# One core, graph layer and expert layer: tables moved ahead of a jump, preparation of weights split in three, dead blocks without a wait

## The chip, the core and the metric

The kernel runs on one core of a Trainium2 chip. The core has a matrix engine (TensorE, PE in the profile, its weight loads PEld), three engines for element-wise work (VectorE = DVE, ScalarE = ACT, GpSimd = POOL), a queue engine that only issues transfers (SyncE = SP), and 16 DMA engines that all queues share. Engines run their own instruction streams and meet at semaphores. The metric is the device time of one execution in microseconds (us). The kernel before takes 1512.19 us, the median of 3 runs (1511.35 to 1514.44).

## The reference

6250 nodes with 256 features, 200000 edges sorted by target.

```python
h   = layernorm(x)
msg = h[src] + relvectors[edge_type]           # 200000 edges
red = segment_sum(msg, dst)                    # 6250 sums
x   = x + gru_cell(red, h)                     # r, z, n gates, 256 wide
y   = layernorm(x)
mask = top-2 of (y @ Wg + bg) over 8 experts
x   = x + sum over chosen experts e of (gelu(y @ W1[e] + b1[e]) @ W2[e] + b2[e])   # hidden 512
```

## The kernel before

**Preparation (to about 85 us).** The node rows are normalised and written to a table `h_table` in DRAM as two halves of 16 bits. The edges lie in groups of 512; PE turns source, type and target numbers (12 banks), and then the six blocks of the gate weights `w_ih` and `w_hh` and the rows of biases (L1650 to L1665). ACT copies each turned weight block as its high part (`out_weights`, L816), VectorE subtracts to get the low part (`small_weights`, L1101 to L1124). VectorE checks that the edges fit the fast plan and puts the number of violations in `flag`; once flag may be read, each engine loads it into a register and jumps (`paths`, L572): `fast()`, or `general()` for inputs that do not fit. Only `fast()` runs here.

**The loop (about 85 to 1152 us).** `fast()` is a list of half steps h, written by a planner and unrolled. The first 230 rows of groups (the head) are summed by PE as counts against the table held on chip (`head_burst` and `head_piece`; VectorE makes the one-hot operands in `head_build`, L1217, and ACT moves the counts, L860). The tail is gathered from DRAM: POOL issues one indirect transfer per 128 edges (L742), eight to a step n of two half steps, and PE multiplies what landed with one-hot targets (`sums(n)`, L1680). VectorE adds the sums (`add_sums`, L1182). In half steps 3 to 18 VectorE also takes the maximum of one of 16 blocks of expert weights (`weight_max`, L1364), into one buffer `raw`: SP loads the next block only once the maximum of the last is taken (L671, L674). From half step 16 on, 25 tiles of 250 nodes go through the gate network, the second norm, the choice of experts and the numbering of rows (`number`, L1360), and POOL scatters their rows to `expert_rows` (L751). When the last tile's turn comes, SP loads all expert weights, 8 MB (L695).

**The expert part (1152 us to the end).** After the loop each engine leaves its path with a second jump. VectorE then makes the tables (`tables`, L1548): how many blocks of 256 rows each expert has, where each block begins, and which expert it belongs to; 19 small instructions in a chain, the last of which raises `tab_ready`. SP waits for that, for the scatters and for the stores of the nodes, and loads block after block (L719) at an address read from the table (`value_load`, L718). PE turns a block (`turn`, L1947), ACT and VectorE split it into high and low parts (`high_rows` L974, `low_rows` L1602), PE runs two layers (L1967, L1980), VectorE scales (`give`, L1617), and POOL adds the rows to the output with two indirect transfers a block (L796). There are always 56 blocks; those past the last live one hold padding only (dead blocks), and their rows are left out by the bounds check. Since a node can be in blocks of two experts, POOL waits before a block until the blocks of earlier experts have landed; `first_blocks` (L1576) makes the numbers to wait for, and for a dead block b the number is b.

Of the kernel before, what the change touches and what calls it, by code (L numbers as in the profile page):

```python
# [15 lines left out]
ALU = mybir.AluOpType  # L16
# [70 lines left out]
TB = 256  # L87
# [4 lines left out]
WJOBS = 16  # L92

# [244 lines left out]
def gnn_ffn_kernel(nc, x, src, dst, etype, rel, w_ih, w_hh, b_ih, b_hh, Wg, bg, W1, b1, W2, b2,  # L338
# [6 lines left out]
    with ExitStack() as ctx:  # L345
# [62 lines left out]
        with ExitStack() as third:  # L408
# [17 lines left out]
            brow = late("brow", [1, 8, BLOCKS])  # L426
# [171 lines left out]
        def _(sp):  # L598
# [110 lines left out]

            sp.wait_ge(tab_ready, 1)  # L710
# [93 lines left out]
        def _(act):  # L804
# [8 lines left out]
            def out_weights(q):  # L813
                act.wait_ge(s_tr, 3 * RT + q + 1)
                w, m = (wih_h, whh_h)[q // 3], q % 3
                nc.scalar.activation(w[:, :, m * 256:(m + 1) * 256],  # L816
                                     P[(6, 7, 2, 3, 4, 5)[q]][:, :].rearrange("p (k m) -> p k m", k=KT), ACT.Copy).then_inc(s_tr_out, 1)
# [103 lines left out]
            def fast():  # L921
                act.wait_ge(s_small, 1)
                move_counts(0)
                for h in range(ENDS):
                    n, s = divmod(h, 2)
                    for i in stage_of(h, 2):
                        bias_hn(i)
# [23 lines left out]
            def general():  # L951
                act.wait_ge(s_small, 1)
# [17 lines left out]
            def high_rows(b):  # L970
# [3 lines left out]
                nc.scalar.activation(xh[:, b % 2, :, :].rearrange("p k t -> p (k t)"), P[5][:, :], ACT.Copy).then_inc(xh_ready, 1)  # L974
# [25 lines left out]
        def _(dve):  # L1000
# [62 lines left out]
            def bases():  # L1063
# [25 lines left out]
                nc.vector.tensor_copy(flag[:, :], P[0][0:1, 0:1])  # L1089
# [3 lines left out]
            def targets():  # L1093
                for r in range(RT):
                    g = min(128, GROUPS - r * 128)
                    dve.wait_ge(s_tr, 2 * RT + r + 1)
# [3 lines left out]
            def small_weights():  # L1100
                dve.wait_ge(s_rel, 16)  # L1101
                link(nc.vector.tensor_scalar(rel_rest, rel_raw, UP, None, ALU.mult))
                for part in range(PARTS):
                    link(nc.vector.tensor_copy(rels[0:R, part, :], rel_rest))
                    if part + 1 < PARTS:
                        link(nc.vector.tensor_tensor(rel_rest, rel_rest, rels[0:R, part, :], ALU.subtract))
                dve.wait_ge(s_weights, 16 * 5)
# [7 lines left out]
                dve.wait_ge(s_tr_out, 2 * RT + 6)  # L1115
                for q in range(6):
                    (low_w, high_w), m = ((wih_l, wih_h), (whh_l, whh_h))[q // 3], q % 3
                    nc.vector.tensor_tensor(low_w[:, :, m * 256:(m + 1) * 256],
                                            P[(6, 7, 2, 3, 4, 5)[q]][:, :].rearrange("p (k m) -> p k m", k=KT),
                                            high_w[:, :, m * 256:(m + 1) * 256], ALU.subtract)  # L1120
# [4 lines left out]
                dve.wait_ge(s_zero, 1)  # L1125
                dve.wait_ge(s_groups, 16 * (len(ZONES) + 1))
# [27 lines left out]
            nc.vector.memset(ok[:, :], 0.0).then_inc(s_flag, 1)  # L1154
# [28 lines left out]

            def head_keys():
# [4 lines left out]
                for first, end, k, aw, size, c in zone_batches():  # L1189
                    ins = nc.vector.tensor_copy(group_f[0:size, c], group_i[0:size, c])  # L1190
                ins.then_inc(s_groups, 1)
# [207 lines left out]

            before_paths = count[0]  # L1400

            def fast():
# [3 lines left out]
                small_weights()  # L1406
                head_keys()
                for h in range(ENDS):
# [49 lines left out]
                    if h == WJOBS + 5:  # L1458
                        weight_scales()

            def general():
                count[0] = before_paths
                small_weights()
# [24 lines left out]
                for b in range(BANDS):  # L1488
# [43 lines left out]
                    for _, tiles, windows in runs:  # L1532
                        if windows * WIN > T * tiles:
                            link(nc.vector.memset(acc[:, :, at + T * tiles:at + windows * WIN], 0.0))
                        at += windows * WIN

            paths(dve, fast, general)

            late = [0]

            def after(ins):
                late[0] += 1
                ins.then_inc(late_chain, 1)
                dve.wait_ge(late_chain, late[0])

            def tables():
                first, lower, blocks = rowc[0:1, 0:NE], rowc[0:1, NE:NE + NE * NE], rowc[0:1, NE + NE * NE:NROWC]
                lower = lower.rearrange("p (a b) -> p a b", a=NE)  # L1548
                dve.wait_ge(slots_ready, TILES)
                n_e, n_b, cum = nb[:, 0:NE], nb[:, NE:2 * NE], nb[:, 2 * NE:3 * NE]  # L1550
                wide = len_[:, 0:NE, :]
                after(nc.vector.tensor_tensor(n_e, carry[0:1, :], first, ALU.subtract))
                after(nc.vector.tensor_scalar_add(nb_i[:, 0:NE], n_e, float(TB - 1)))
                after(nc.vector.tensor_scalar(nb_i[:, NE:2 * NE], nb_i[:, 0:NE], 8, None, ALU.logical_shift_right))
                after(nc.vector.tensor_copy(n_b, nb_i[:, NE:2 * NE]))
                after(nc.vector.tensor_tensor(wide, lower, n_b.unsqueeze(1).to_broadcast([1, NE, NE]), ALU.mult))
                after(nc.vector.tensor_reduce(cum, wide, AX, ALU.add))
                shape = [1, BLOCKS, NE]
                after(nc.vector.tensor_tensor(le[:, :, :], cum.unsqueeze(1).to_broadcast(shape), blocks.unsqueeze(2).to_broadcast(shape), ALU.is_le))
                of, before, past, rest, row, which = [brow[:, n, :] for n in range(6)]  # L1560
                step = nb[:, 3 * NE:4 * NE]
                nc.vector.memset(step, 0.0)
# [456 lines left out]
```

## Time and profile before

| | |
|---|---|
| median of 3 runs | 1512.19 us |
| profiled execution | 1510.94 us, its span 1508.6 us |
| PE busy | 1272.0 us, 84% of the span |
| DVE, ACT, POOL busy | 65%, 47%, 65% |
| mean granted clock of PE | 0.921 of full |

The profiled execution has 2.3 us outside its span. It is 1.25 us under the median of the runs. Parts of the page show busy shares in 40 slices of 37.7 us; where an engine waits and for whom is read from the timeline and from the groups of waits. A time in a row is counted from the start of the span.

### The profile page before, as it was taken

The page shows a single profiled execution, that of the slowest core. Times are in us where ns is not written, and L with a number is a line of the kernel's source. Part 1 is how long each engine was busy: PE and PEld are TensorE (multiplying, and loading weights), DVE is VectorE, ACT ScalarE, POOL GpSimd, SP SyncE. Part 2 cuts the span into 40 slices and gives each one's busy share as a digit, 9 for nine tenths or more (in the row PEclk, how much of TensorE's full clock was granted, in tenths as well). Part 3 has the DMA queues.
Part 4 walks back from the last instruction along what each step waited for, and adds up shares of the span by engine and source line. Part 5 has one row for each costly group of instructions (what it writes and reads, how often), then busy time and mean ns, then how long its engine had stood idle before and what let it go on. Part 6 is the DMA issues. An engine that isn't in the chain of part 4 may idle for free. (4 is left out here: it accounts for less than half of the span.)

```text
span 1508.6 us, 35899 instructions
## 1 busy us (share of the span) xinstructions
PE 1272.0 (84%) x12781; PEld 1043.0 (69%) x12781; DVE 982.7 (65%) x2766; ACT 713.0 (47%) x1465; POOL 984.3 (65%) x868
## 2 busy tenths in 40 slices
PE   1258898999999989999999988787871999999995
PEld 1235576767777767666777777676771899999994
DVE  7856655766777666787788877776564555555552
ACT  6524344554555434444444433333231676776773
POOL 2077775777777777777777777777742355555554
PEclk9559999999999999999999999898975899999998
DMA  9586634544555444554554444444437455555551
GB/s 291 174 210 199 187 105 113 137 138 140 142 145 143 126 127 132 140 143 143 143 143 141 144 132 116 119 117 117 112 80 275 101 90 93 93 88 93 93 89 25
DMA packets 131973, 201.49 MB, mean 134 GB/s; under 512 B 28358, under 2 KB 99551, under 8 KB 130643
## 3 DMA queue, kind: packets, MB, share of 16 engines
q0 software_dynamic: 60032, 110.76, 31.0%
q1 hardware_dynamic: 71763, 88.35, 20.1%
q8 instruction: 111, 1.82, 0.5%
q14 instruction: 67, 0.55, 0.1%
HBM read 152.08 MB, written 51.10 MB: 135 GB/s over the span
## 5 line engine op out<-in xcount | busy, mean ns | idle before, releaser
L742 POOL DMA_INDIRECT ring<-h_table,idx x648 | 673.8, 1040 | 270.6 <-issue 211.8
L1753 PE MATMUL P<-hs,amat 128*126 128x512 f16 (+2 forms) x1470 | 380.6, 391 | 0.0
L860 ACT ACTIVATE amat<-P 128x300 f16<-128x300 f32 (+2 forms) x436 | 183.0, 470 | 246.7 <-PE P L1740 244.4
L796 POOL DMA_INDIRECT out_dram<-yo,xrows x112 | 177.4, 1584 | 165.4 <-DVE yo L1617 111.0
L1753 PEld LDWEIGHTS P<-hs,amat 128*126 128x126 f16 (+2 forms) x1470 | 173.0, 132 | 81.2 <-issue 6.3
L1735 PE MATMUL P<-cone,lone 128*128 128x294 f16 (+5 forms) x920 | 179.2, 297 | 41.4 <-ACT amat L860 30.1
L1608 DVE SCALAR_TENSOR_TENSOR gl<-gT,scales,gh 128x512 f16<-128x512 f32 x112 | 84.7, 757 | 140.0 <-ACT gh L987 140.0
L751 POOL DMA_INDIRECT expert_rows<-xrow,slots x100 | 123.7, 1237 | 64.0 <-DVE slots L1360 35.0
L1217 DVE TENSOR_TENSOR cone<-src_t,twice 128x1176 f16<-128x1176 f16 (+5 forms) x230 | 165.1, 718 | 0.0
L1967 PE MATMUL P<-xh,w_all 128*128 128x256 f16 x896 | 158.1, 275 | 0.0
L1980 PE MATMUL P<-w_all,gh 128*128 x896 | 149.8, 273 | 0.7 <-DVE gl L1608 0.7
L1735 PEld LDWEIGHTS P<-cone,lone 128*128 128x128 f16 x920 | 79.3, 101 | 96.7 <-ACT amat L860 45.0
L983 ACT ACTIVATE gT<-P,b1cur,scales 128x256 f32<-128x256 f32 x224 | 113.3, 555 | 44.4 <-PE P L1967 44.4
L1967 PE MATMUL P<-xl,w_all 128*128 128x256 f16 x448 | 123.2, 275 | 0.0
L1980 PE MATMUL P<-w_all,gl 128*128 x448 | 122.1, 273 | 0.0
L1217 DVE TENSOR_TENSOR lone<-slo,twice 128x512 f16<-128x512 f16 x230 | 96.1, 418 | 32.4 <-PE P L1735 32.3
L863 ACT ACTIVATE amat<-P 128x500 f16<-128x500 f32 (+2 forms) x106 | 53.6, 511 | 120.4 <-PE P L1740 110.0
L1680 PE MATMUL P<-onehot,ring 128*128 128x48 f16 x2592 | 87.7, 189 | 23.6 <-DMA ring<-h_table,idx 23.5
L1787 PE MATMUL P<-h_h,whh_h 128*128 128x250 f32 x300 | 93.6, 312 | 6.2 <-DVE h_l L1282 6.1
L1680 PEld LDWEIGHTS P<-onehot,ring 128*128 128x128 f16 x2592 | 80.7, 100 | 25.4 <-DMA ring<-h_table,idx 25.4
L1967 PEld LDWEIGHTS P<-xh,w_all 128*128 x896 | 88.5, 99 | 10.5 <-issue 0.2
L1980 PEld LDWEIGHTS P<-w_all,gh 128*128 128x128 f16 x896 | 87.7, 98 | 11.1 <-issue 0.9
(244 smaller groups left out, 2663.9 us busy)
## 6 DMA issues: line engine op xcount, KB each, us to landing
raw<-in_L_ffn_W_dram SPq DMA_DIRECT2D x32, 512.0 KB
xrows<-expert_rows SPq DMA_DIRECT2D x56, 257.0 KB, 3.3
ring<-h_table,idx POOLq DMA_INDIRECT x648
w_parts<-parts SPq DMA_DIRECT2D x16, 512.0 KB, 7.7
w_all<-w_parts SPq DMA_DIRECT2D x8, 1024.0 KB, 15.5
h_in<-h_table SPq DMA_DIRECT2D x25, 250.0 KB
x<-in_x_dram SPq DMA_DIRECT2D x25, 250.0 KB
out_dram<-x SPq DMA_DIRECT2D x25, 250.0 KB
```

The costliest lines, as they stand in the source:

```text
L742: nc.gpsimd.indirect_dma_start(out=ring[:, r, j, :], out_offset=None, in_=h_dram, in_offset=bass.IndirectOffsetOnAxis(ap=idx[:, slot, g * ...
L751: nc.gpsimd.indirect_dma_start(out=xs_dram, out_offset=bass.IndirectOffsetOnAxis(ap=slots[:, i % 2, c * 2 + j:c * 2 + j + 1], axis=0), in_ ...
L796: nc.gpsimd.indirect_dma_start(out=out, out_offset=bass.IndirectOffsetOnAxis(ap=xrows[:, b % XR, j, D:D + 1].bitcast(I32), axis=0), in_=yo ...
L860: nc.scalar.activation(amat[:, b % 2, :, s * aw:(s + 1) * aw], bank[:, 0:HIS * aw].rearrange("p (h w) -> p h w", w=aw), ACT.Copy).then_inc ...
L983: ins = nc.scalar.activation(gT[:, b % 2, s, :], P[2 + p % 3][:, (s % 2) * TB:(s % 2 + 1) * TB], ACT.Gelu, bias=b1cur[:, b % 2, s:s + 1], ...
L1217: return nc.vector.tensor_tensor(chunk_pairs(buf, row, size), of.unsqueeze(2).to_broadcast(shape), nums.unsqueeze(1).to_broadcast(shape), ...
L1680: ins = nc.tensor.matmul(to, ring[:, r * STEP_G + g, j, at:at + 128], targets_full(k, g * GC + j), start=False, stop=(g == STEP_G - 1 and ...
L1735: nc.tensor.matmul(counts_of(g, aw)[:, 0:HI * aw], src_of[:, m, :, t], dst_of[:, m, :, t], start=(n == 0), stop=(n == k - 1)).then_inc(a_u ...
L1753: nc.tensor.matmul(both, amat[:, b % 2, hi, 0:used], hs[:, hi, :], start=(hi == 0), stop=False)
L1787: ins = nc.tensor.matmul(to, a[:, k, row + m * 128:row + (m + 1) * 128], b[:, k, :], start=(n == 0), stop=(n == len(ops) - 1))
L1967: ins = nc.tensor.matmul(to, weights(b, a * WCH + k * H + s * 128, 128), v[:, b % 2, k, :], start=(n == 0), stop=(n == len(ops) - 1))
L1980: ins = nc.tensor.matmul(to, a[:, b % 2, s, j * 128:(j + 1) * 128], weights(b, (2 + w) * WCH + s * D, D), start=(n == 0), stop=(n == len(o ...
```

## The change

1. PE turns weight blocks 0 and 1 and the biases ahead of the check for violations, blocks 2 to 5 where all six stood; ACT copies accordingly.
2. `flag` counts as known when it is written (L1089 of before), not after the targets are copied.
3. `small_weights` is split: ahead of the loop VectorE makes the relation vectors, low parts 2, 3, 4 and the group numbers; low parts 0, 1, 5, the router weights and the biases come at the end of half step 1. PE and ACT wait for them at half step 3.
4. `tables()` is called at the end of `fast()` and `general()`, ahead of the jump.
5. SP reads the addresses of blocks 0 and 1 before it waits for scatters and stores.
6. Block b is turned into bank 5 or 1 in turn, not always bank 5, and so waits for the split of block b-2, not b-1.
7. `first_blocks` gives dead blocks the number of live blocks to wait for, where it was b; five instructions become two.

```diff
             def out_weights(q):
-                act.wait_ge(s_tr, 3 * RT + q + 1)
+                act.wait_ge(s_tr, (2 if q < 2 else 3) * RT + q + 1)
...
-                nc.vector.tensor_copy(flag[:, :], P[0][0:1, 0:1])
+                nc.vector.tensor_copy(flag[:, :], P[0][0:1, 0:1]).then_inc(s_flag, 1)
...
+            def low_gates(jobs):
+                for q in jobs:
+                    dve.wait_ge(s_tr_out, 2 * RT + q + 1)
+                    (low_w, high_w), m = ((wih_l, wih_h), (whh_l, whh_h))[q // 3], q % 3
+                    ins = nc.vector.tensor_tensor(low_w[:, :, m * 256:(m + 1) * 256],
+                                                  P[GATE_BANKS[q]][:, :].rearrange("p (k m) -> p k m", k=KT),
+                                                  high_w[:, :, m * 256:(m + 1) * 256], ALU.subtract)
+                ins.then_inc(s_small, 1)
...
             def fast():
...
                 build(0)
-                small_weights()
+                small_relations()
+                low_gates((2, 3, 4))
+                group_numbers()
                 head_keys()
...
+                    if h == 1:
+                        low_gates((0, 1, 5))
+                        small_weights()
...
+                tables()
...
             sp.wait_ge(tab_ready, 1)
+            rows_at = [block_row(b) for b in range(2)]
             for n in range(2):
                 sp.wait_ge(scattered[n], 64 * ((TILES + 1 - n) // 2))
...
-                at = sp.value_load(tab[0:1, b:b + 1], min_val=0, max_val=NE * RS)
+                at = rows_at[b] if b < 2 else block_row(b)
...
             def turn(b):
                 pe.wait_ge(x_in[b % XR], 16 * (b // XR + 1))
-                if b:
-                    pe.wait_ge(xl_ready, b)
+                if b >= 2:
+                    pe.wait_ge(xl_ready, b - 1)
...
-                        ins = nc.tensor.transpose(P[5][:, at:at + 128], xrows[:, b % XR, j, k * 128:(k + 1) * 128], ident[:, :])
+                        ins = nc.tensor.transpose(P[5 - 4 * (b % 2)][:, at:at + 128], xrows[:, b % XR, j, k * 128:(k + 1) * 128], ident[:, :])
...
-                after(nc.vector.tensor_tensor(dead, dead, blocks, ALU.mult))
-                after(nc.vector.tensor_tensor(earlier, earlier, dead, ALU.max))
```

PE ahead of the loop. `wnat` holds the gate weights, `nat` the edge numbers, `vsum` the violations; before, from the check on:

```order
L1644 MATMUL P<-vsum,ones 128x1 [waits s_viol,s_ones]
L1650 MATMUL P<-ident,nat 128x128 [waits s_tr_out,s_natd]
...
L1662 MATMUL P<-ident,wnat 128x128 [waits s_wnat]
L1662 MATMUL P<-ident,wnat 128x128 x7
L1662 MATMUL P<-ident,wnat 128x128 [waits s_dst_out]
...
L1665 MATMUL P<-ident,bias_rows 128x44
L574 TENSOR_LOAD flag [waits s_flag,s_tr_out]
```

And now:

```order
L1664 MATMUL P<-ident,wnat 128x128 [waits s_wnat]
L1664 MATMUL P<-ident,wnat 128x128 x7
L1675 MATMUL P<-ident,bias_rows 128x44
L1678 MATMUL P<-vsum,ones 128x1 [waits s_viol,s_ones]
L1684 MATMUL P<-ident,nat 128x128 [waits s_tr_out,s_natd]
...
L1664 MATMUL P<-ident,wnat 128x128 [waits s_dst_out]
L1664 MATMUL P<-ident,wnat 128x128 x3
...
L575 TENSOR_LOAD flag [waits s_flag,s_tr_out]
```

Eight of the 24 turns of weights and the turn of the biases have moved ahead of the check; sixteen turns are left between the edge numbers and the jump.

SP after the loop, before (`x_stored` counts the stores of nodes, `scattered0` and `scattered1` the scatters to `expert_rows`):

```order
L718 TENSOR_LOAD tab [waits s_init,scattered1,x_stored,scattered0,tab_ready]
L718 ISA x2
L719 ISA
L719 DMA xrows<-expert_rows 128x2x257
L718 TENSOR_LOAD tab
L718 ISA x2
L719 ISA
L719 DMA xrows<-expert_rows 128x2x257
L721 DMA b2bc<-in_L_ffn_b_dram 128x2048
```

And now:

```order
L712 TENSOR_LOAD tab [waits tab_ready]
L712 ISA x2
L712 TENSOR_LOAD tab
L712 ISA x2
L724 ISA [waits s_init,x_stored,scattered1,scattered0]
L724 DMA xrows<-expert_rows 128x2x257
L724 ISA
L724 DMA xrows<-expert_rows 128x2x257
L726 DMA b2bc<-in_L_ffn_b_dram 128x2048
```

Two reads of the table have moved from behind the waits for scatters and stores to a place ahead of them.

VectorE at the end of `fast()`, before: the last tile's numbers, the jump, and behind it (at the second piece) the first table instruction:

```order
L1359 TENSOR_REDUCE slot_f<-prod 125x4 [waits dve_chain]
L1360 CAST slots<-slot_f 125x4 [waits dve_chain]
L575 UNCONDITIONAL_BRANCH
...
L1552 TENSOR_TENSOR nb<-carry,rowc 1x8 [waits slots_ready]
L1553 TENSOR_SCALAR nb_i<-nb 1x8 [waits late_chain]
```

And now:

```order
L1374 CAST slots<-slot_f 125x4 [waits dve_chain]
L1427 TENSOR_TENSOR nb<-carry,rowc 1x8 [waits slots_ready]
L1428 TENSOR_SCALAR nb_i<-nb 1x8 [waits late_chain]
...
L1448 TENSOR_TENSOR tab<-brow 1x56 [waits late_chain]
L576 UNCONDITIONAL_BRANCH [waits tab_ready]
```

The chain that makes the tables stands ahead of the jump, and the jump waits for its end.

## Rows read from the trace of the kernel before

**Rows 1.** The page: busy tenths of PE and its clock, 40 slices of 37.7 us.
```profile
PE   1258898999999989999999988787871999999995
PEclk9559999999999999999999999898975899999998
```

**Rows 2.** Stretches of the expert part: busy us (instructions) per engine, PE clock, DMA share, GB/s.
```profile
1172.40:1177.10 4.70, 4.70 (x24) 3.32 (x24) 3.14 (x11) 3.62 (x5) 0.00 (x0) 0.50 0.75 255
1177.20:1190.00 12.80, 12.80 (x120) 11.60 (x119) 7.00 (x13) 10.06 (x18) 3.25 (x2) 1.00 0.14 14
1190.00:1300.00 110.00, 110.00 (x1010) 99.47 (x1008) 58.57 (x97) 76.88 (x136) 61.05 (x39) 1.00 0.56 90
```

**Rows 3.** Timeline ahead of the loop: start, us, engine, line, tiles [idle before <-releaser].
```profile
69.23 2.89 PE L1662 MATMUL P<-ident,wnat 128*128 128x128 f32 x16
72.93 0.26 PE L1665 MATMUL P<-ident,bias_rows 44*128 44x44 f32 x1
74.97 1.16 POOL L742 DMA_INDIRECT ring<-h_table,idx  x1 [48.36 <-issue]
```

**Rows 4.** Timeline of PE and VectorE, first half steps.
```profile
93.55 0.82 PE L1680 MATMUL P<-onehot,ring 128*128 128x48 f16 x16 [3.15 <-DMA ring<-h_table,idx]
94.52 0.26 DVE L1182 TENSOR_TENSOR acc<-P,acc 128x96 f32 x1 [7.30 <-PE P L1680]
```

**Rows 5.** The 16 maxima of expert weights, as a group and single, and PE's wait.
```profile
L1364 DVE TENSOR_REDUCE wmax<-raw 128x1 f32<-128x1024 f32 x16 | 19.5, 1220 | 34.5 <-DMA raw<-in_L_ffn_W_dram 34.5
102.45 1.22 DVE L1364 TENSOR_REDUCE wmax<-raw 128x1 f32<-128x1024 f32 x1 [3.86 <-DMA raw<-in_L_ffn_W_dram]
178.96 1.22 DVE L1364 TENSOR_REDUCE wmax<-raw 128x1 f32<-128x1024 f32 x1 [2.70 <-DMA raw<-in_L_ffn_W_dram]
180.96 0.48 PE L1688 MATMUL P<-onehot,onetype 128*128 128x48 f16 x8 [1.60 <-DVE acc L1182]
```

**Rows 6.** Stretch of the first gathers, columns as in rows 2.
```profile
74.00:89.00 15.00, 6.10 (x38) 5.53 (x38) 12.12 (x48) 1.15 (x3) 11.29 (x10) 0.64 1.01 199
```

**Rows 7.** VectorE around the jump and the tables, timeline.
```profile
1158.32 0.15 DVE L1552 TENSOR_TENSOR nb<-carry,rowc 1x8 f32<-1x8 f32 x1 [5.61 <-issue]
1163.46 0.20 DVE L1573 TENSOR_TENSOR tab<-brow 1x56 int32<-1x56 f32 x1
```

**Rows 8.** SP's instructions by line: duration ns min/median/max, first and last start; last its timeline.
```profile
L714 SPq EVENT_SEMAPHORE  x1: 28/28/28, 1164.8 to 1164.8; - x1
L719 SPq FUSED_REGOPS  x5: 42/42/48, 1165.7 to 1170.9; - x5
DMA to landing us min/median/max: 2.8/5.1/5.7
1165.86 1.59 SPq L719 DMA_DIRECT2D xrows<-expert_rows  x2
```

**Rows 9.** The first blocks, timeline of PE and VectorE.
```profile
1168.88 1.09 PE L1947 MATMUL P<-ident,xrows 128*128 128x128 f32 x4 [17.09 <-DMA xrows<-expert_rows]
1170.63 0.69 DVE L1602 TENSOR_TENSOR xl<-P,xh 128x512 f16<-128x512 f32 x1 [5.25 <-ACT xh L974]
1171.47 1.09 PE L1947 MATMUL P<-ident,xrows 128*128 128x128 f32 x4 [1.50 <-DVE xl L1602]
1172.39 0.39 PE L1967 MATMUL P<-xh,w_all 128*128 128x256 f16 x1
```

**Rows 10.** POOL's last transfers, timeline.
```profile
1492.38 1.56 POOL L796 DMA_INDIRECT out_dram<-yo,xrows  x1 [2.95 <-DMA out_dram<-yo,xrows]
1494.25 1.56 POOL L796 DMA_INDIRECT out_dram<-yo,xrows  x1 [0.30 <-issue]
1498.06 1.56 POOL L796 DMA_INDIRECT out_dram<-yo,xrows  x1 [2.25 <-issue]
```

**Rows 11.** The last output of VectorE, and POOL's drain behind its last transfer.
```profile
1492.89 0.75 DVE L1617 SCALAR_TENSOR_TENSOR yo<-P,scales,b2bc 128x512 f32<-128x512 f32 x1 [2.57 <-PE P L1980]
L345 POOLq DRAIN  x1: 9978/9978/9978, 1498.4 to 1498.4; - x1
```

More of the change, by code:

```diff
@@ L92 @@
 WJOBS = 16
+GATE_BANKS = (6, 7, 2, 3, 4, 5)
 def edge_groups():
@@ L425, in gnn_ffn_kernel @@
             len_ = late("len", [1, BLOCKS, NE])
-            brow = late("brow", [1, 8, BLOCKS])
+            brow = late("brow", [1, 7, BLOCKS])
             firsts = late("firsts", [1, 2 * BLOCKS], I32)
@@ L1182, in add_sums, with group_numbers @@
                     nc.vector.tensor_tensor(w, got, w, ALU.add).then_inc(acc_added, 1)
+            def group_numbers():
+                dve.wait_ge(s_groups, 16 * (len(ZONES) + 1))
+                for first, end, k, aw, size, c in zone_batches():
+                    ins = nc.vector.tensor_copy(group_f[0:size, c], group_i[0:size, c])
+                ins.then_inc(s_groups, 1)
+                dve.wait_ge(s_zero, 1)
             def head_keys():
@@ L1459, in fast @@
                         weight_scales()
+                tables()
             def general():
                 count[0] = before_paths
+                late[0] = 0
+                small_relations()
+                low_gates((2, 3, 4))
+                low_gates((0, 1, 5))
                 small_weights()
@@ L1535, in general @@
                         at += windows * WIN
+                tables()
             paths(dve, fast, general)
[L1539 to L1562, printed above, removed]
-                nc.vector.tensor_reduce(of, le[:, :, :], AX, ALU.add)
-                after(nc.vector.tensor_scalar(which, blocks, -float(TB), None, ALU.mult))
-                after(nc.vector.tensor_tensor(step[:, 0:NE - 1], carry[0:1, 1:NE], carry[0:1, 0:NE - 1], ALU.subtract))
-                after(nc.vector.scalar_tensor_tensor(step, n_b, float(TB), step, ALU.mult, ALU.add))
-                after(nc.vector.tensor_tensor(len_[:, :, :], le[:, :, :], step.unsqueeze(1).to_broadcast(shape), ALU.mult))
-                after(nc.vector.tensor_scalar(row, which, carry[0:1, 0:1], float(-TB), ALU.add, ALU.add))
-                nc.vector.tensor_scalar(past, of, float(NE) - 0.5, float(NE * RS), ALU.is_ge, ALU.mult)
-                after(nc.vector.tensor_reduce(before, len_[:, :, :], AX, ALU.add))
-                after(nc.vector.tensor_scalar(tab[:, BLOCKS:2 * BLOCKS], of, float(NE - 1), None, ALU.min))
-                after(nc.vector.tensor_tensor(row, row, before, ALU.add))
-                nc.vector.tensor_tensor(tab[:, 0:BLOCKS], row, past, ALU.max).then_inc(tab_ready, 1)
-                dve.wait_ge(tab_ready, 1)
@@ L1579, in first_blocks @@
                 shape = [1, BLOCKS, NE]
[L1580 to L1581 removed]
+                earlier = brow[:, 6, :]
                 after(nc.vector.tensor_tensor(len_[:, :, :], le[:, :, :], n_b.unsqueeze(1).to_broadcast(shape), ALU.mult))
[L1583 removed]
                 after(nc.vector.tensor_reduce(earlier, len_[:, :, :], AX, ALU.add))
[L1585 to L1586 removed]
                 nc.vector.tensor_scalar_add(brow_i[:, 0:BLOCKS], earlier, 1.0)
@@ L1636, in _, with turn_gates @@
         def _(pe):
+            def turn_gates(wq):
+                n, m = divmod(wq, 3)
+                if wq >= 2:
+                    pe.wait_ge(s_dst_out, wq - 1)
+                for k in range(KT):
+                    for b in range(2):
+                        at = k * 256 + b * 128
+                        ins = nc.tensor.transpose(P[GATE_BANKS[wq]][:, at:at + 128], wnat[:, n, 2 * m + b, k * 128:(k + 1) * 128], ident[:, :])
+                ins.then_inc(s_tr, 1)
             q = 0
```

93 lines of the change are left out of this document (56 added, 37 removed).

## The prediction, as it was put on record

> **What bounds the kernel now.** The kernel works as one long sequence on PE with a few places where PE is held. I read the page's busy slices first: PE is at eight tenths or more in most of the span; the holes are the first two slices (preparation) and the slices around 1150 us (the change from the loop to the expert part) [rows 1]. Then the stretches of the expert part: from 1190 us on PE is busy 110.00 of 110.00 us at full clock [rows 2], and the same holds up to the last blocks. So nothing that the change does there can be worth anything but at its two ends. That leaves three places to read in the timeline: the way into the loop, the way out of it, and POOL's last transfers.
>
> **The way into the loop.** Six weight blocks and the biases are turned by PE from 69.23 us to 73.19 us (72.93 + 0.26) [rows 3]. POOL's path waits for all of them and makes its first gather at 74.97 us, 1.78 us after the biases. In the changed kernel only 16 of the 24 turns are left there; the row of the first 16 turns ends at 69.23 + 2.89 = 72.12 us. So POOL may start 73.19 - 72.12 = 1.07 us earlier. VectorE also makes less ahead of the loop: three low parts, the router weights and the biases, some 3.4 us by their instructions, go to the end of half step 1.
>
> What does PE wait for there? PE is ready long before the first gathers land: it waits 3.15 us for the second half of step 0, until 93.55 us, and VectorE, which has to add those sums, stands idle for 7.30 us up to 94.52 us [rows 4]. So the 3.4 us of VectorE's lead are worth nothing, and the same 3.4 us, moved to the end of half step 1, lie within the 7.30 us of idleness; without that cover they would delay the first addition by up to 3.4 us. PE's and ACT's new wait at half step 3 comes after the first addition, and behind it in VectorE's order, so it finds the work done.
>
> The 1.07 us of POOL's lead are another matter, since POOL's gathers pace the first steps. But a second chain runs beside them: the 16 maxima of expert weights. VectorE waits for the loaded block in all of them (34.5 us for 16) [rows 5]: maximum, load, maximum again, 178.96 - 102.45 = 76.5 us for 14 rounds, 5.47 us a round, and nothing in the round depends on PE or POOL. At 180.96 us PE stands 1.60 us until VectorE, released by the fifteenth maximum (178.96 us, 1.22 us long), has added the sums [rows 5]. The chain starts with a load that SP issues behind the filling of `expert_rows`; the change moves nothing there. Whatever PE wins before 181 us it will stand and wait for at that place. I cost the way into the loop at 0. Bounds: below, one more gather (128 rows of 1 KB, 131 KB, at the 199 GB/s of the saturated stretch [rows 6] is 0.66 us) goes in front of the first load, so 0.7 us slower; above, the whole 1.07 us, if the loads come earlier as well.
>
> **The way out of the loop.** VectorE's last number is done at 1152.71 us, then the jump costs 5.61 us, and the tables run from 1158.32 to 1163.66 us, 5.34 us [rows 7]. Ahead of the jump they would run from 1152.8 to 1158.2 us, 5.5 us earlier. SP however is not released by them: its last wait, for scatters and stores, ends at 1164.8 us, 1.1 us after the tables [rows 8]. So the earlier tables alone give 0. The jump now costs VectorE 1158.2 + 5.6 = 1163.8 us; it is next wanted at 1170.63 us for the first split [rows 9], so it is covered by some 5 us (with the two small reads behind the jump); a jump of over 11 us would show.
>
> What the earlier tables allow is the reading of two addresses ahead of the wait. Now SP issues the first block at 1165.86 us, 1.06 us after its release, with one read between, and the second at about 1167.07 us [rows 8]. With both addresses in registers only the steps from L719 on are left, 0.16 us, so with 0.05 us for the release the first goes at 1165.01 us (0.85 us earlier) and the second after 0.42 us of issue and 0.2 us of registers at 1165.65 us (1.4 us earlier). PE begins the first turn 3.02 us after the issue (1168.88), so now at 1168.03 us. The second turn now waits for the split of block 0 until 1171.47 us [rows 9]; with a bank of its own it needs only its rows. These land at most 4.4 us after their issue (1171.47 - 1167.07), the least of the landings is 2.8 us, so between 1168.5 and 1170.05 us. The first layer needs the split of block 0, done at 1171.32 us now and 1170.47 us then, and the second turn to be through, 0.92 us after its start. So it starts between 1170.6 and 1171.0 us, where it starts at 1172.39 us: 1.4 to 1.8 us, I take 1.5 us. Bounds: 0.1 us, if the second block lands as late as the slowest of the six (5.7 us); 1.8 us above.
>
> PE's clock is at half (1.2 GHz) from there to 1177.1 us and at full (2.4 GHz) from 1177.2 us [rows 2]: the 24 matmuls of the first layer all ran at half, 0.2 us each, 4.7 us, where full speed would take 2.4 us. In the changed kernel the turns and the first layer follow each other with less of a hole (1.50 us of one is gone), so the rise can come earlier in the work. Bounds: 2.3 us gained, 0.4 us lost if it comes later; I take 0.35 us, near to the row as it is.
>
> **The end.** The inputs and the reference give the eight experts 8, 6, 10, 6, 4, 5, 12 and 3 blocks, 54 of 56; blocks 54 and 55 are dead. POOL waits 2.95 us for landings before block 54 and 2.25 us before block 55 [rows 10]. Block 54 still waits for all 54 live ones. Block 55 no longer waits for block 54: its output is ready at 1493.64 us [rows 11], so it follows block 54, 1494.25 + 1.56 + 0.30 = 1496.11 us, where it started at 1498.06 us: 1.95 us. POOL's drain and the end come behind it [rows 11]. Bounds: 0, if the drain does not follow the last transfer; 2.0 us.
>
> **Sum.** 0 + 1.5 + 0.35 + 1.95 = 3.8 us. The profiled execution took 1510.94 us (span 1508.6), which gives 1507.1 us; the median of the runs is 1.25 us above it, so 1508.4 us there. All lower bounds together give 0.7 + 0.4 - 0.1 = 1.0 us slower, all upper ones 1.07 + 1.8 + 2.3 + 2.0 = 7.2 us faster.
>
> **The rivals.**
> A, the sum, 1508.4 us, its own range 1506.8 to 1510.0.
> B, POOL's lead comes through: the chain of maxima ends earlier too, or PE's wait at 180.96 us shrinks. 1.07 us more, 1507.3 us. For it: the gathers hold PE as well (3.15 us) [rows 4]. Against: the 1.60 us at 180.96 us [rows 5].
> C, the tables hold SP: if the release at 1164.8 us hangs on the tables and not on the landings, the first block goes 5.5 us earlier on top of the 0.85 us, less what the landings allow: 1508.4 - 5.5 = 1502.9 us. Against: 1.1 us between the tables' end and the release. The Trainium skill ("Runtime: NRT & Kernel Launch", section on instruction fetch mechanics) says that a taken branch out of the fetched window has to fetch its target by DMA before going on. VectorE's 5.61 us of idleness at the jump agree; by that rule alone a reader would book 5.5 us for the tables.
> D, slower: the rounds of maximum and load become longer, because the gathers now meet the loads at other moments. Place: L1364, 14 rounds ahead of PE's wait at 180.96 us. Price: 14 times the change of a round of 5.47 us; 0.27 us a round eat the 3.8 us, 0.49 us a round make the kernel 3 us slower, 1515.2 us. For it: both use the same 16 DMA engines, full in the first stretch (share 1.01) [rows 6]. Against: the gathers come at the same pace as before, just 1.07 us sooner.
> E, the second block lands late and the clock rises late: 0.1 + 0 + 1.95 = 2.05 us, 1510.1 us.
>
> **How the numbers follow.** A 0.53, B 0.17, C 0.04, D 0.07, E 0.19. About 0.2%, 3.0 us, can be told from no change here (the three runs lie 3.1 us apart). Of A some 0.42 lies beyond 3.0 us, of B 0.14, of C all: faster 0.60. D gives slower 0.05, the rest of it no change; E and the rest of A no change: 0.35. The range from 1504.8 to 1511.2 us leaves out C, most of D and the ends of the others.
>
> **What would show it.** Right: POOL's first gather near 73.9 us, PE's wait for VectorE near 181 us grown by about that lead; the tables ahead of VectorE's idle stretch of 5 to 6 us; SP's first block within 0.3 us of its release, the first layer 1.5 us nearer to that release; block 55 at 0.3 us behind block 54. Wrong: PE past 181 us by a microsecond earlier or later; SP released by the tables; a second turn that waits long for its rows; the same drain end in spite of an earlier last transfer.

## The result, and the profile after

The changed kernel takes 1507.53 us (median of 11 runs, 1498.97 to 1513.26); the kernel before took 1512.19 us in the same comparison (11 runs, 1509.05 to 1514.44). The ratio is 0.9957, 95% interval 0.9941 to 0.9973, or 6.5 us (4.1 to 8.9). The ratio is formed from all runs and is not that of the two medians, which lie 4.7 us apart; the means lie 4.9 us apart. Forecast were 3.8 us and 1508.4 us. The profiled execution took 1504.72 us, its span 1502.6 us.

The page, busy tenths and clock of PE; it answers to [rows 1]:

```profile
PE   1257898999999988999989899787862999999996
PEclk8659999999999999999999998898976899999998
```

Three stretches of the expert part, columns as in [rows 2]:

```profile
1169.10:1172.00 2.90, 2.90 (x14) 2.04 (x15) 2.51 (x7) 1.57 (x3) 0.00 (x0) 0.50 0.98 327
1172.10:1184.90 12.80, 12.80 (x119) 11.43 (x118) 6.33 (x11) 10.82 (x20) 3.16 (x2) 1.00 0.24 57
1190.00:1300.00 110.00, 110.00 (x1010) 99.51 (x1008) 59.87 (x98) 76.05 (x134) 61.79 (x39) 1.00 0.57 91
```

PE is full at 1190 us as before. Its clock is at half (1.2 GHz) for 2.9 us of the first layer and full (2.4 GHz) after; in [rows 2] it was at half for 4.7 us. From the first layer's first matmul to the second layer's first one, the same 48 matmuls and one turn of a block take 7.19 us (1169.05 to 1176.24), where they took 7.99 us (1172.39 to 1180.38).

The way into the loop, timeline of PE, VectorE and POOL; [rows 3 to 5]:

```profile
68.87 2.24 PE L1664 MATMUL P<-ident,wnat 128*128 128x128 f32 x16
72.84 1.18 POOL L747 DMA_INDIRECT ring<-h_table,idx  x1 [46.49 <-issue]
...
92.82 0.26 DVE L1192 TENSOR_TENSOR acc<-P,acc 128x96 f32 x1 [6.35 <-PE P L1703]
102.80 1.22 DVE L1378 TENSOR_REDUCE wmax<-raw 128x1 f32<-128x1024 f32 x1 [5.87 <-DMA raw<-in_L_ffn_W_dram]
179.92 1.22 DVE L1378 TENSOR_REDUCE wmax<-raw 128x1 f32<-128x1024 f32 x1 [2.98 <-DMA raw<-in_L_ffn_W_dram]
181.92 0.36 PE L1711 MATMUL P<-onehot,onetype 128*128 128x48 f16 x8 [3.19 <-DVE acc L1192]
```

POOL is 2.13 us earlier (0.35 us of it because the check for violations came earlier), but the fifteenth maximum stands within 1 us of where it stood, and PE's wait for VectorE behind it has grown from 1.60 to 3.19 us. PE passes the place 0.96 us later than before: in this execution POOL's lead is gone at 182 us, as forecast.

The way out, timeline of VectorE, SP and PE; [rows 7 to 9]:

```profile
1151.73 0.15 DVE L1427 TENSOR_TENSOR nb<-carry,rowc 1x8 f32<-1x8 f32 x1
1157.36 0.20 DVE L1448 TENSOR_TENSOR tab<-brow 1x56 int32<-1x56 f32 x1
1162.57 0.17 DVE L1619 COPY b1cur<-bias 128x4 f32 x1 [5.01 <-issue]
...
1163.41 1.00 SPq L724 DMA_DIRECT2D xrows<-expert_rows  x2
...
1166.47 2.12 PE L1972 MATMUL P<-ident,xrows 128*128 128x128 f32 x8 [15.70 <-DMA xrows<-expert_rows]
1169.05 0.39 PE L1992 MATMUL P<-xh,w_all 128*128 128x256 f16 x1 [0.47 <-DVE xl L1623]
```

The tables now stand ahead of VectorE's idle stretch. The first block leaves 0.2 us after SP's release (1.06 us before), both turns run as one piece of 8, and the first layer starts 5.9 us after the release, where it was 7.6 us. SP's last wait by its line (duration ns, first and last start), as in [rows 8]:

```profile
L719 SPq EVENT_SEMAPHORE  x1: 27/27/27, 1163.2 to 1163.2; - x1
```

The chain of work that ended last (start, us, what), where the prediction says that SP waits for scatters and stores:

```profile
1140.93 0.70 DVE x L1322
1141.65 21.51 DMA out_dram<-x
1163.21 0.03 issue
1163.24 0.05 SPq L724
```

SP is released by the store of the last tile's nodes, 250 KB, which lands 21.5 us after its issue. SP issued the 8 MB of expert weights from 1130.02 us on. The Trainium skill ("DMA: Bandwidth & Descriptors", section on queues, rings and completion order) says that on each DMA engine the descriptors of one issuing queue are taken in the order of its ring; the store, on the same queue and behind the 8 MB, agrees.

The store is not alone. POOL's last scatter, issued at 1156.45 us, landed at 1162.93 us by the semaphores' updates in the trace, 0.2 us before the store: without the store SP would have waited nearly as long. POOL's scatters go through another queue than SP's transfers (software_dynamic and hardware_dynamic on the page), so the order within SP's queue does not account for them. In six of the twelve executions with the 8 MB loaded in one go the store lands last, in the other six the scatter, by up to 1.6 us, as in this chain of e1 (the first of the experiments below):

```profile
1159.60 6.35 DMA expert_rows<-xrow,slots
```

The end, POOL's transfers in the timeline, and its drain by its line; [rows 10, 11]:

```profile
1488.35 1.56 POOL L801 DMA_INDIRECT out_dram<-yo,xrows  x1 [3.05 <-DMA out_dram<-yo,xrows]
1490.21 1.56 POOL L801 DMA_INDIRECT out_dram<-yo,xrows  x1 [0.30 <-issue]
1492.07 1.56 POOL L801 DMA_INDIRECT out_dram<-yo,xrows  x1 [0.30 <-issue]
1493.94 1.56 POOL L801 DMA_INDIRECT out_dram<-yo,xrows  x1 [0.30 <-issue]
```

```profile
L346 POOLq DRAIN  x1: 11173/11173/11173, 1491.2 to 1491.2; - x1
```

Block 55 (1492.07 us) follows block 54 at 0.30 us. The last transfer ends at 1495.50 us and the drain at 1491.2 + 11.2 = 1502.4 us, 6.9 us behind it as before. The two traces, place by place:

| | before | after | difference so far |
|---|---|---|---|
| last numbers of the loop done | 1152.71 | 1151.70 | 1.0 |
| SP's release | 1164.8 | 1163.2 | 1.6 |
| first layer | 1172.39 | 1169.05 | 3.3 |
| first transfer of block 54 | 1492.38 | 1488.35 | 4.0 |
| first transfer of block 55 | 1498.06 | 1492.07 | 6.0 |
| span | 1508.6 | 1502.6 | 6.0 |

From SP's release to the end 4.4 us were won where 3.8 us were forecast. The other 1.6 us lie ahead of it, in places priced at nothing. One pair of traces can't tell whether they belong to the change.

### The profile page after: what moved, and what is told of

It reads as the page before. It is cut to its first block, busy times and chain, and to the rows that moved or that the text cites. A ratio compares the mean times of both kernels' runs of the same rounds, so it can differ in the third digit from the quotient of the medians.

```text
span 1502.6 us, 35896 instructions
## 1 busy us (share of the span) xinstructions
PE 1262.2 (84%) x12781; PEld 1035.0 (69%) x12781; DVE 981.3 (65%) x2762; ACT 712.9 (47%) x1465; POOL 989.6 (66%) x868
## 4 chain that ended last, share of the span: by engine, by line
PE 59%; DVE 14%; DMA 13%; issue 4%; ACT 4%; POOL 2%; SPq 2%; DVEq 1%; POOLq 0%; ACTq 0%
PE P L1776 13%; PE P L1810 12%; PE P L1992 10%; PE P L2005 9%; DMA raw<-in_L_ffn_W_dram 7%; PE P L1758 5%; PE P L1703 3%; DMA ring<-h_table,idx 3%; POOL ring L747 2%; PE P L1972 2%; DVE cone L1231 2%; DMA out_dram<-x 1%; PE P L1694 1%; DVE wmax L1378 1%; PE P L1839 1%
## 5 line engine op out<-in xcount | busy, mean ns | idle before, releaser
L756 POOL DMA_INDIRECT expert_rows<-xrow,slots x100 | 129.6, 1296 | 61.3 <-DVE slots L1374 32.0
L2005 PEld LDWEIGHTS P<-w_all,gh 128*128 128x128 f16 x896 | 87.7, 98 | 11.2 <-issue 0.9
```

Source lines behind the costliest of these rows:

```text
L756: nc.gpsimd.indirect_dma_start(out=xs_dram, out_offset=bass.IndirectOffsetOnAxis(ap=slots[:, i % 2, c * 2 + j:c * 2 + j + 1], axis=0), in_ ...
L2005: ins = nc.tensor.matmul(to, a[:, b % 2, s, j * 128:(j + 1) * 128], weights(b, (2 + w) * WCH + s * D, D), start=(n == 0), stop=(n == len(o ...
```

## The experiments

Twelve kernels in three series of four; the kernels of a series and the kernel before ran side by side.

| what ran | median us | before us | ratio to before, 95% interval |
|---|---|---|---|
| e1 dead blocks alone | 1510.35 | 1514.28 | 0.9967 (0.9948 to 0.9985) |
| e2 tables, early reads, bank | 1511.03 | 1514.28 | 0.9981 (0.9960 to 1.0003) |
| e3 parts 1 to 3 alone | 1509.03 | 1514.28 | 0.9955 (0.9932 to 0.9977) |
| e4 tables alone | 1512.42 | 1514.28 | 0.9987 (0.9964 to 1.0011) |
| e5 changed kernel | 1506.15 | 1515.53 | 0.9941 (0.9921 to 0.9961) |
| e6 changed, without parts 1 to 3 | 1509.99 | 1515.53 | 0.9974 (0.9955 to 0.9994) |
| e7 changed, second buffer | 1507.80 | 1515.53 | 0.9951 (0.9935 to 0.9966) |
| e8 changed, weights in two parts | 1507.29 | 1515.53 | 0.9936 (0.9913 to 0.9960) |
| e9 kernel before | 1513.73 | 1513.90 | 0.9995 (0.9968 to 1.0022) |
| e10 parts 1 to 3 alone | 1509.72 | 1513.90 | 0.9969 (0.9940 to 0.9997) |
| e11 changed, POOL held up | 1507.63 | 1513.90 | 0.9949 (0.9921 to 0.9977) |
| e12 changed, e7 and e8 together | 1504.15 | 1513.90 | 0.9938 (0.9914 to 0.9961) |

**e1, dead blocks alone.**

```diff
-                after(nc.vector.tensor_tensor(dead, dead, blocks, ALU.mult))
-                after(nc.vector.tensor_tensor(earlier, earlier, dead, ALU.max))
```

> The kernel before with part 7 of the change alone (dead blocks get the number of live blocks). By the prediction's step: POOL waits for landings ahead of block 54 as before (2.95 us), block 55 follows it at 0.30 us where it waited 2.25 us, POOL's drain ends some 7 us behind the last transfer as in both kernels: 1.95 us less, 1510.2 us against 1512.19. Rival: the drain waits for something else and ends where it did, no difference; then the time from block 54's first transfer to the end of the span stays at 16.2 us (by the prediction's step 14.3 us).

POOL's timeline:

```profile
1493.54 1.56 POOL L796 DMA_INDIRECT out_dram<-yo,xrows  x1 [2.85 <-DMA out_dram<-yo,xrows]
1495.40 1.56 POOL L796 DMA_INDIRECT out_dram<-yo,xrows  x1 [0.30 <-issue]
1497.26 1.56 POOL L796 DMA_INDIRECT out_dram<-yo,xrows  x1 [0.30 <-issue]
```

Block 55 starts 3.72 us after block 54 (5.68 us before), and the span ends 14.2 us after block 54's start (16.2 before): 1.95 us, the term as forecast. The median shows 3.9 us and the interval 2.3 to 7.9 us, more than the term; no place in the trace shows the rest. In the same series e4, in whose trace nothing is won, is 1.9 us under the kernel before, and in e9 twelve runs of the kernel before lie 1.5 us in mean under its other runs, so such an excess need not come from the change.

**e4, tables alone, and e2, tables with early reads and bank.** The edits are those of the change.

> The kernel before with part 4 alone (tables ahead of the jump; SP reads and the bank as before). By the prediction: the tables end 5.5 us earlier, VectorE stands idle 4 to 6 us at the jump behind them, SP's release does not move (11.5 to 12.1 us after the last numbers), the first layer starts 7.6 us after the release: no difference, 1512.2 us. Rival C: the release comes 5.5 us earlier, 1506.7 us.

> The kernel before with parts 4, 5 and 6 (tables ahead of the jump, SP reads two addresses ahead of its waits, second turn in its own bank); the preparation and the end as before. By the prediction: the first block leaves 0.2 us after SP's release (1.06 us before), the first layer starts some 5.9 us after the release (7.59 us before), the clock's rise gives 0.3 to 1 us on top: 1.8 to 2.7 us less, about 1510 us. Rival C (the tables hold SP): SP's release comes 5.5 us earlier after the last numbers than the 12.1 us of before, and the time falls by 6 to 7 us, 1505.5 us. A third view, from the two traces: SP's release hangs on the last store of nodes, which landed 21.5 us after its issue, behind the 8 MB of expert weights; then the release stays within 1 us of where it was, counted from the issue of those weights.

e4, timeline of VectorE, SP and PE:

```profile
1158.58 0.20 DVE L1434 TENSOR_TENSOR tab<-brow 1x56 int32<-1x56 f32 x1
1164.81 0.17 DVE L1601 COPY b1cur<-bias 128x4 f32 x1 [6.04 <-issue]
...
1165.66 1.59 SPq L719 DMA_DIRECT2D xrows<-expert_rows  x2
...
1171.39 1.09 PE L1949 MATMUL P<-ident,xrows 128*128 128x128 f32 x4 [1.50 <-DVE xl L1605]
1172.31 0.39 PE L1969 MATMUL P<-xh,w_all 128*128 128x256 f16 x1
```

Counted from the last numbers (1152.92 us here), the tables end 5.1 us earlier than in [rows 7], and nothing follows from it: SP is released 11.7 us after the last numbers (12.1 before), block 0 leaves at 1165.66 us (1165.86 in [rows 8]), the first layer starts 0.1 us from where it did. Rival C falls. The rule it leaned on, the Trainium skill's section on instruction fetch ("Runtime: NRT & Kernel Launch"), agrees with the idleness, which stays with the jump (5.2 us from it to the first read of an address, 6.04 us of idleness up to the first computing instruction); but no one waits for VectorE there.

e2, SP and PE:

```profile
1174.66 1.00 SPq L723 DMA_DIRECT2D xrows<-expert_rows  x2
...
1177.79 1.94 PE L1953 MATMUL P<-ident,xrows 128*128 128x128 f32 x8 [15.08 <-DMA xrows<-expert_rows]
1180.38 0.39 PE L1973 MATMUL P<-xh,w_all 128*128 128x256 f16 x1 [0.65 <-DVE xl L1609]
```

From the issue of block 0 to the first layer it is 5.72 us, in the changed kernel 5.64, in e4 6.65 and in the kernel before 1172.39 - 1165.86 = 6.53 us [rows 8, 9]. With the 0.85 us won between release and issue that makes 1.7 us, where the term was 1.5. It repeats: from the release to the first layer it is 7.6 to 7.7 us in the six executions without parts 5 and 6 and 5.8 to 6.0 us in seven of the eight with them; the eighth is e11. In the median, e2 is 3.2 us below the kernel before, and 1.4 us below e4; its interval reaches just over 1, so the timing alone does not show the gain.

**e3 and e10, parts 1 to 3 alone, and e6, the changed kernel without them.** The edits are those of the change.

> The kernel before with parts 1, 2 and 3 (gate weights, flag, split of small weights); all behind the loop as before. By the prediction's step: POOL's first gather comes 1 to 2 us earlier, the chain of 16 maxima stands where it stood (fifteenth near 179 us), PE's wait for VectorE near 181 us grows, and PE passes that place within 1 us of before: no difference, 1512.2 us. Rival B: the lead comes through, 1.1 to 2.1 us less at the end of the loop and in the time, 1510.1 to 1511.1 us. Rival D: the rounds of maximum and load grow from 5.47 us to 5.7 us or more, over 3 us slower.

> The changed kernel with parts 1 to 3 undone (preparation as before; parts 4 to 7 as in the changed kernel). By the prediction's step the way into the loop is worth 0: the time is that of the changed kernel within 1.5 us. Rival B, in the size that the run of parts 1 to 3 alone gave it: 4 to 6 us slower than the changed kernel. A third view: the difference of parts 1 to 3 alone to the kernel before is scatter of the loop, whose last numbers came between 1152 and 1164 us in five executions with nothing changed in it; then this one is again 0.

> Parts 1 to 3 alone once more, beside the kernel before measured as its own rival. Prediction's step: 0, within 1.5 us of that series. Rival B as the runs show it so far (6.0 us less than the kernel before in parts 1 to 3 alone, 3.4 us less than without them in the changed kernel): 2 to 5 us less. The theory behind it: at 181 to 186 us two chains meet, the maxima with their loads and POOL's gathers; where the loads came early (the first maximum at 99 to 101 us) PE waited 2.5 to 4.3 us for gathered rows without parts 1 to 3, and 0 to 1 us where POOL had its lead.

All three say that these parts are worth something. In means, e3 is 1508.2 us against 1514.25 us (6.0 us), e10 1509.2 us against 1513.2 us for e9 in its series (4.0 us), and the changed kernel 1507.2 us against 1510.6 us for e6 (3.4 us); the standard error of each difference is 1.4 to 2.0 us. Against e4, in whose trace nothing is won, e3 is 4.2 us faster. Each difference lies over two standard errors from the prediction's 0, which falls; from rival B's 1.07 us only that of e3 does, so B's price is too small by e3, and not shown to be by e6 or e10 alone.

Why the profile of before said 0 is seen when its place is read in other executions in which nothing ahead of the loop's end was changed. First maximum, and PE's wait for gathered rows near 181 us; e6, then e9, then e1:

```profile
101.37 1.22 DVE L1368 TENSOR_REDUCE wmax<-raw 128x1 f32<-128x1024 f32 x1 [4.18 <-DMA raw<-in_L_ffn_W_dram]
185.52 0.57 PE L1682 MATMUL P<-onehot,ring 128*128 128x48 f16 x16 [2.55 <-DMA ring<-h_table,idx]
```

```profile
100.80 1.22 DVE L1364 TENSOR_REDUCE wmax<-raw 128x1 f32<-128x1024 f32 x1 [2.92 <-DMA raw<-in_L_ffn_W_dram]
185.95 0.82 PE L1680 MATMUL P<-onehot,ring 128*128 128x48 f16 x16 [3.87 <-DMA ring<-h_table,idx]
```

```profile
100.29 1.22 DVE L1364 TENSOR_REDUCE wmax<-raw 128x1 f32<-128x1024 f32 x1 [2.22 <-DMA raw<-in_L_ffn_W_dram]
183.93 0.82 PE L1676 MATMUL P<-onehot,ring 128*128 128x48 f16 x16 [3.29 <-DMA ring<-h_table,idx]
```

In [rows 5] the first maximum came at 102.45 us; in the other five executions with the old preparation it came at 99.2 to 101.4 us, and PE waited 1.4 to 3.9 us between 178 and 186 us for rows that POOL had gathered, not for VectorE. Two chains meet there, maxima with their loads and POOL's gathers, and which of them is late changes from one execution to the next. The prediction had the one in which the loads were late. With parts 1 to 3, three of five executions (the changed kernel twice and e3) show no such wait at 181 to 186 us, but one of 1.7 to 4.1 us for VectorE, the wait that the prediction named; e10 shows one for rows of 0.5 us, and e8, whose POOL began late (73.96 us), one of 4.3 us. POOL's first gather comes at 73.3 us on average over these five and at 74.5 us over the six without: 1.2 us earlier, so the 2.13 us of the first pair are not the rule. The numbers of the fifth tile come at 430.8 us on average over the five with parts 1 to 3 and at 434.2 us over the six without, 3.4 us apart. At the loop's end the same groups stand at 1155.8 and 1155.9 us, with single executions from 1151.7 to 1163.6 us: that the 3.4 us live on to the end is not seen in these traces. The timed series show that parts 1 to 3 are worth something, not by which way.

**e11, POOL held up.** VectorE also waits for the five fills ahead of its work at half step 1.

```diff
             table_whole(pool)
+            for t in (oT, rT, x2h, x2l, parts):
+                nc.gpsimd.memset(t[:, :, :], 0.0).then_inc(idled, 1)
```

> The changed kernel with POOL held up by some 4 us ahead of its first gather (five fills of buffers that are idle then). If the way into the loop is worth 0 because another chain takes up POOL's lead, the first 2 us of this delay cost nothing and the rest up to 2 us: 0 to 2 us slower than the changed kernel. If POOL's start counts in full: 4 us slower, and the time is that of the changed kernel without parts 1 to 3 or above it.

Timeline of POOL and PE:

```profile
76.15 1.17 POOL L750 DMA_INDIRECT ring<-h_table,idx  x1 [0.18 <-issue]
...
186.73 0.82 PE L1707 MATMUL P<-onehot,ring 128*128 128x48 f16 x16 [3.51 <-DMA ring<-h_table,idx]
```

POOL begins 3.3 us later than in the changed kernel, PE waits 3.51 us for rows again, and the fifth tile's numbers come at 436.3 us (431.5 us in both traces of the changed kernel). So the lead is worth its time up to there. But the run's mean is 6.8 us under the kernel before (5.4 us under e9), and the changed kernel's were 4.9 and 8.5 us under it. With the 4.3 us that the parts behind the loop are worth in the traces (1.7 us of e2, 1.95 us of e1 and 0.6 us of the clock), a kernel that had lost the whole gain of parts 1 to 3 would lie 4.3 us under. The standard error is 1.6 to 1.8 us, so the run decides neither way, and it stays open how much of the gain comes by POOL's lead.

In this execution PE waits 1.24 us for the rows of the second block, and the first layer starts 6.5 us after SP's release: the late second block that rival E named, which the changed kernel's own traces do not show.

**e7, a second buffer for the maxima.** SP's part of the edit; VectorE and ACT wait accordingly.

```diff
-                if job:
-                    sp.wait_ge(w_maxed, job)
-                load_raw(job)
+                if job >= 2:
+                    sp.wait_ge(w_maxed, job - 1)
+                load_raw(job, raws[job % 2], raws_loaded[job % 2])
```

> The changed kernel with a second buffer for the 16 maxima (the buffer of the split weights, idle until then), so that each load may run beside the maximum of the block before. By the theory that the chain of maximum and load takes up POOL's lead: VectorE's waits for loaded blocks (34.5 us before) shrink to under 10 us, the fifteenth maximum comes earlier, PE's wait for VectorE near 181 us goes, and 1 to 3 us of lead come out at 205 us and at the end. Rival: the gathers pace these steps as well; then PE's waits turn into waits for gathered rows, and the time stays within 1 us. Slower, if the loads, now closer together, make the gathers longer than the 1.3 us each that they take before 215 us.

The groups of maxima, and POOL's group of gathers from 310 to 1095 us:

```profile
L1380 DVE TENSOR_REDUCE wmax<-raw 128x1 f32<-128x1024 f32 x8 | 9.7, 1212 | 4.6 <-DMA raw<-in_L_ffn_W_dram 4.5
L1380 DVE TENSOR_REDUCE wmax<-parts 128x1 f32<-128x1024 f32 x8 | 9.7, 1210 | 0.0
...
L749 POOL DMA_INDIRECT ring<-h_table,idx x483 | 509.7, 1055 | 152.5 <-issue 123.1 <-PE P L1765 15.2 <-PE P L1705 11.8
```

VectorE's wait shrinks from 36.4 to 4.6 us, and the fifteenth maximum comes at 171.65 us for 179.92. The thirteenth tile is done 9.4 to 9.7 us ahead of the changed kernel's two traces. At the loop's end (1154.8 us) the lead is gone, and the time is that of the changed kernel. From 310 us on POOL takes 509.7 + 152.5 us for its gathers and some 125 us for scatters, of 785 us, and waits for PE in less than 30 us of them: a lead of PE is given back to POOL.

**e5, the changed kernel again.** 

> The changed kernel once more, as the mark for the next three, which ran beside it. Both theories: about 0.9957 of the kernel before. In its trace the first layer starts 5.9 us after the last landing that SP waits for (8.0 us before), and POOL's last transfer ends 7.15 us after the start of block 54's first (9.1 us before).

 Both stages came as expected (5.9 and 7.15 us); the 8.0 us given there for the kernel before fit the landing of the scatter, and from that of the store, which came last, it is 7.6 us. Its profiled execution took 1515.42 us, 10.7 us more than the first one, with the same code. POOL's gathers from 620 to 940 us, the first execution, then this one:

```profile
L747 POOL DMA_INDIRECT ring<-h_table,idx x196 | 206.8, 1055 | 59.7 <-issue 49.4 <-PE P L1763 7.3 <-PE P L1703 2.4
```

```profile
L747 POOL DMA_INDIRECT ring<-h_table,idx x187 | 206.7, 1105 | 59.4 <-issue 47.5 <-PE P L1763 8.8 <-PE P L1703 2.1
```

The same issuing time made 187 gathers for 196. Over all fourteen executions the mean gather of this stretch (1055 to 1105 ns) and the time from the tenth tile's numbers to the eighteenth's (314.4 to 326.7 us) rise together (correlation 0.88). So the loop's length goes with POOL's time for a gather, which changes from one execution to the next; what changes it is not shown.

**e8, the 8 MB in two parts, and e12, both edits.**

```diff
-                if i == FREE_TILE:
+                if i in W_TURNS:          # {TILES - 2: range(0, 3), TILES - 1: range(3, NE)}
...
-                    for e in range(NE):
+                    for e in W_TURNS[i]:
```

> The changed kernel with the 8 MB of expert weights loaded in two parts: three experts one tile earlier (about 1110 us), five where all eight were. By the theory that SP's release hangs on a store of nodes and scatters held up behind these 8 MB: the last store lands some 6 us after its issue (21.5 us in the changed kernel), the last scatter about 2 us after POOL's last transfer (5.3 us), SP is released 3 to 4 us earlier after the last numbers, 3 to 3.5 us faster than the changed kernel. Rival: 3 MB ahead of the last tile's rows hold up its store and load, which take the last tile with them: as many us lost in the last two tiles as won behind them, no difference or slower.

> The changed kernel with the second buffer for the maxima and the expert weights loaded in two parts, together. If their gains stand side by side: the loop's end as with the second buffer alone, SP released 2.5 us earlier after the last numbers than in the changed kernel (8.9 us for 11.5), 2 to 3 us faster than the changed kernel, 0.992 to 0.993 of the kernel before. Rival: POOL's gathers pace the loop from 310 us on, so the second buffer brings nothing, and 3 MB ahead of the last tile cost there what the release wins: the time of the changed kernel, 0.994 to 0.996.

e8, chain that ended last; e12, timeline of PE:

```profile
1164.56 4.20 DMA expert_rows<-xrow,slots
1168.78 0.05 SPq L724
```

```profile
1119.27 1.02 PE L1801 MATMUL P<-ident,h_in 125*128 125x125 f16 x8 [5.14 <-DMA h_in<-h_table]
```

Both landings come sooner: the store lands 10.3 us (e8) and 9.3 us (e12) after its issue, 19.3 to 22.1 us in the twelve executions without the split, and the last scatter 4.2 us after its issue, 6.1 to 7.1 us without. The scatter now holds SP. The first layer starts 14.9 us (e8) and 14.8 us (e12) after the last numbers, 17.4 us in the changed kernel: 2.5 us won. The price that the rival named shows in e12 alone: PE waits 5.14 us for the last tile's rows, 2.70 us in the changed kernel, and from the 22nd tile's numbers to the 25th's it is 56.6 us, where the changed kernel's two traces have 54.3 and 54.6 us. In e8 it is 54.5 us, and that wait is 2.08 us. So the theory is seen twice, its rival in one of two executions. e12 has the lowest median, 1504.15 us; its interval overlaps that of the changed kernel, so it isn't shown to be faster.

**e9, the kernel before against itself.** 

> The kernel before, unchanged, as if it were a changed one: it tells how far two series of the same kernel lie apart here. In the two earlier series of experiments the kernel before stood higher (1514 to 1516 us) than in the first comparison (1512 us), and the run with the tables alone, for which every trace says 0, came out 2 us under it. Expected: a ratio of 1.000 within 0.0015; if it is 0.998 to 0.999, the same amount is to be taken off every gain that these series show.

 0.9995 (0.9968 to 1.0022): no offset proved, but the means lie 1.5 us apart, and the interval is 8 us wide. Differences of 2 us in the table above mean nothing by themselves; the stages in the traces do.

## Why the prediction was right, and where it was not

The time was inside the range, 0.9 us from the number. Its steps:

- **Way into the loop, 0: wrong, and the largest miss.** The traced mechanism was there (PE's wait near 181 us grew to 3.19 us), but the step took one execution's order of two chains for the rule. Timed by themselves, parts 1 to 3 are worth 3.4 to 6.0 us; the changed kernel's two means, less the 4.3 us of the parts behind the loop, leave 0.6 and 4.2 us for them. POOL's lead was sized well (1.07 us; 1.2 us on average); what it is worth was not: the fifth tile comes 3.4 us earlier, more than the upper bound. How the rest comes about is open (e11).
- **Work moved to half step 1: right.** VectorE still waits 6.35 us before its first addition (7.30 in [rows 4]).
- **Tables alone 0: right** (e4). That SP waits for landings and not for tables was right too; that these landings, a store and a scatter, are late behind 8 MB of loads, the prediction did not see.
- **First layer 1.5 us: right**, 1.7 us measured.
- **Clock 0.35 us: right in kind, too small.** The clock rose earlier, and the two first layers took 0.8 us less in the first pair of traces. From the first layer to block 54 it is 319.4 us in the mean of the eight traces with the bank, 320.0 us in the six without: 0.6 us.
- **The end 1.95 us: right** to the hundredth, in e1 and after.

Rivals: C fell with e4. D did not come: the maxima's 14 rounds take 77.1 us for 76.5. E did not come in the changed kernel's traces. B was named with the right place and, by e3, too small a price. The three steps behind the loop give 4.3 us; the prediction came out in its range because its number for these was sound and the first comparison shows little more (4.7 us between the medians). That is luck in part: with the way into the loop at 3.4 to 6.0 us the sum would be 7.7 to 10.3 us, and the second series of the changed kernel shows 8.5 us in means.

## What to carry to other kernels

Where two chains meet within a microsecond or two, one profiled execution shows which was late that time; price both, or read a second trace before you write 0. Look for what is issued ahead of the small transfers that a wait hangs on: here a 250 KB store and a scatter both landed late behind 8 MB, and taking away one of them would have left the other. And a lead given to one engine in the first tenth of a long loop must be followed to the engine that paces the rest, here POOL.

## What the runs showed that was not expected

- A store of 250 KB took 21.5 us to land when 8 MB of loads were issued ahead of it (from 11.6 us before on), 10.3 us behind 5 MB in e8 (issued at 1149.75 us, landed at 1160.0 us), and within 5.8 us for the tile before in the changed kernel, ahead of the loads (issued at 1123.84 us; SP's load that waits for it went at 1129.66 us). POOL's last scatter took 6.5 us behind the 8 MB and 4.2 us where they were loaded in two parts.
- The same kernel's executions lie up to 17 us apart (the kernel before: 1506.37 to 1523.11 us in one series), and the mean of POOL's gathers between 620 and 940 us moves from 1055 to 1105 ns from one profiled execution to another.
- VectorE's jump took less time where the tables stand ahead of it: from the jump to the next instruction of any kind it is 5.5 to 5.8 us in the five executions with the tables behind it and 3.7 to 5.2 us in the nine with them ahead. The idleness in the profile's rows (5.61 us in [rows 7], 5.01 and 6.04 us in the changed kernel and in e4) hides this, as the later two hold the read of an address as well. No one waited for VectorE there, so it won nothing; why it is shorter is not shown.
